# 180 of TensorE's fulfilled semaphore waits left out of a two-pass gated linear attention block

## The diff under test

Each helper of TensorE's program takes a list `seen` of semaphores, and leaves out its wait for these. The order of the work then names them call by call: 180 waits in all, among them 35 for v_ready, 33 for ki_ready, 29 for at_ready, 19 for qi_ready, 16 for ek_ready and 12 for osq_ready. In each case a wait that TensorE has passed earlier, or passes in the same piece of work, implies the one left out. Matmuls, their order and their increments stay, and so do the programs of the other engines. The bank of keep_clock(8) is written in another form, with the same 128 columns. The helpers not shown are changed in the same manner.

```diff
-            def project_z(kh):
+            def project_z(kh, *, seen=""):
 
                 g = group_of(kh)
                 n = layer(g)
                 if g == 0:
-                    pe.wait_ge(f_copied[kh], 2 * KS)
+                    if "f_copied" not in seen:
+                        pe.wait_ge(f_copied[kh], 2 * KS)
                 if g > 0:
-                    pe.wait_ge(f_loaded[g % NF], f_need(g))
+                    if "f_loaded" not in seen:
+                        pe.wait_ge(f_loaded[g % NF], f_need(g))
                 if kh == KH0 + NA:
-                    pe.wait_ge(f_copied[2], 2 * KS)
+                    if "f_copied" not in seen:
+                        pe.wait_ge(f_copied[2], 2 * KS)
                 if kh > 0:
-                    pe.wait_ge(gate_ready, kh)
+                    if "gate_ready" not in seen:
+                        pe.wait_ge(gate_ready, kh)
                 for j in range(TILES):
                     tok = tokens(kh)[:, j * P:(j + 1) * P]
                     nc.tensor.matmul(pGV[:, 0, j], tok, Whi[n][:, 0, :], start=True, stop=False)
                     last = nc.tensor.matmul(pGV[:, 0, j], tok, Wlo[n][:, 0, :], start=False, stop=True)
                 last.then_inc(z_done, 1)
 
...
-            def project_q(kh):
+            def project_q(kh, *, seen=""):
                 if kh > 0:
-                    pe.wait_ge(qi_ready, kh)
+                    if "qi_ready" not in seen:
+                        pe.wait_ge(qi_ready, kh)
                 project(pQ[:, 0:S // 2 if kh < KH0 else S], layer(group_of(kh)), queries(kh), "q").then_inc(q_done, 1)
 
...
-            def sum_gate(kh, r_before):
+            def sum_gate(kh, r_before, *, seen=""):
 
                 n = (kh >= KH0) + (kh >= KH0 + NA)
                 pe.wait_ge(gate_lo_ready, kh + 1)
                 if kh > 0:
-                    pe.wait_ge(ek_ready, kh)
+                    if "ek_ready" not in seen:
+                        pe.wait_ge(ek_ready, kh)
                 if r_before > 0:
-                    pe.wait_ge(r_raw_ready, r_before)
+                    if "r_raw_ready" not in seen:
+                        pe.wait_ge(r_raw_ready, r_before)
...
-            def attend_early(g):
+            def attend_early(g, *, seen=""):
                 kh, b = halves_of(g)[0], g - G0
                 m = masks_before(g, 0)
-                pe.wait_ge(at_ready, m + 1)
-                pe.wait_ge(v_ready, KH0 + 2 * (b + 1))
+                if "at_ready" not in seen:
+                    pe.wait_ge(at_ready, m + 1)
+                if "v_ready" not in seen:
+                    pe.wait_ge(v_ready, KH0 + 2 * (b + 1))
                 if ends_layer(g - 1):
-                    pe.wait_ge(o_r_ready, g)
+                    if "o_r_ready" not in seen:
+                        pe.wait_ge(o_r_ready, g)
                 else:
-                    pe.wait_ge(msln_ready, g)
+                    if "msln_ready" not in seen:
+                        pe.wait_ge(msln_ready, g)
...
-            mean_x(2); multiply_head(0, pHead[0]); keep_clock(8, pGV[:, 0].rearrange("p j a -> p (j a)")); project_z(0)
-            multiply_head(1, pHead[1]); multiply_gate(1, pO); project_v(0); var_x(2); project_z(1); project_v(1)
+            mean_x(2); multiply_head(0, pHead[0]); keep_clock(8, pGV[:, 0, 0]); project_z(0)
...
-            project_q(19); attend_early(9); project_v(19); project_z(21); project_r(10, 20); scores_early(10)
-            attend_early(10); project_z(22); project_v(20); project_q(21); scores_late(12, 0); mean_square(10)
-            sum_gate(21, 12); scores_late(12, 1); project_z(23); project_r(12, 22); project_k(21); attend_early(11)
-            project_v(21); sum_gate(22, 13); scores_late(13, 0); mean_square(11); project_q(22); project_v(22)
...
+            attend_early(10, seen="at_ready msln_ready v_ready"); project_z(22); project_v(20); project_q(21)
+            scores_late(12, 0, seen="at_ready ki_ready qi_ready"); mean_square(10, seen="osq_ready")
+            sum_gate(21, 12, seen="ek_ready"); scores_late(12, 1); project_z(23); project_r(12, 22)
+            project_k(21, seen="ki_ready"); attend_early(11, seen="at_ready msln_ready v_ready")
+            project_v(21, seen="v_ready"); sum_gate(22, 13, seen="ek_ready")
+            scores_late(13, 0, seen="at_ready qi_ready"); mean_square(11, seen="osq_ready")
```

More of the change, by code:

```diff
@@ L886, in project_z, with project_v @@
                 last.then_inc(z_done, 1)
-            def project_v(kh):
+            def project_v(kh, *, seen=""):
                 n = layer(group_of(kh))
                 if kh > 0:
-                    pe.wait_ge(v_ready, kh if kh < KH0 else 2 * kh - KH0)
+                    if "v_ready" not in seen:
+                        pe.wait_ge(v_ready, kh if kh < KH0 else 2 * kh - KH0)
                 for j in range(TILES):
@@ L901, in project, with project_k, project_r @@
                 return nc.tensor.matmul(to, Wlo[n][:, m, :], moving, start=False, stop=True)
-            def project_q(kh):
+            def project_q(kh, *, seen=""):
                 if kh > 0:
-                    pe.wait_ge(qi_ready, kh)
+                    if "qi_ready" not in seen:
+                        pe.wait_ge(qi_ready, kh)
                 project(pQ[:, 0:S // 2 if kh < KH0 else S], layer(group_of(kh)), queries(kh), "q").then_inc(q_done, 1)
-            def project_k(kh):
+            def project_k(kh, *, seen=""):
                 if kh > 0:
-                    pe.wait_ge(ki_ready, kh)
+                    if "ki_ready" not in seen:
+                        pe.wait_ge(ki_ready, kh)
                 project(pK, layer(group_of(kh)), tokens(kh), "k").then_inc(k_done, 1)
-            def project_r(g, c_before):
-                pe.wait_ge(ek_ready, c_before)
+            def project_r(g, c_before, *, seen=""):
+                if "ek_ready" not in seen:
+                    pe.wait_ge(ek_ready, c_before)
                 halves = halves_of(g)
@@ L933, in sum_gate, with scores0 @@
                 last.then_inc(c_done, 1)
-            def scores0(g, x):
+            def scores0(g, x, *, seen=""):
                 kh = 2 * g + x
@@ L940, in scores0 @@
                 else:
-                    pe.wait_ge(q_spread[g % 2], (g + 1) // 2 * (H * DMA))
-                pe.wait_ge(ki_ready, kh + 1)
+                    if "q_spread" not in seen:
+                        pe.wait_ge(q_spread[g % 2], (g + 1) // 2 * (H * DMA))
+                if "ki_ready" not in seen:
+                    pe.wait_ge(ki_ready, kh + 1)
                 if g > 0 and x == 0:
-                    pe.wait_ge(at_ready, 2 * g)
+                    if "at_ready" not in seen:
+                        pe.wait_ge(at_ready, 2 * g)
                 for line in range(2 * TILES):
@@ L952, in scores0, with attend0 @@
                 a.then_inc(a_done, 1)
-            def attend0(g, x):
+            def attend0(g, x, *, seen=""):
                 kh = 2 * g + x
-                pe.wait_ge(at_ready, 2 * g + 2)
-                pe.wait_ge(v_ready, kh + 1)
+                if "at_ready" not in seen:
+                    pe.wait_ge(at_ready, 2 * g + 2)
+                if "v_ready" not in seen:
+                    pe.wait_ge(v_ready, kh + 1)
                 if x == 0 and g > 0:
                     if ends_layer(g - 1):
-                        pe.wait_ge(o_r_ready, g)
+                        if "o_r_ready" not in seen:
+                            pe.wait_ge(o_r_ready, g)
                     else:
@@ L969, in attend0, with scores_early @@
                 o.then_inc(att_done, 1)
-            def scores_early(g):
+            def scores_early(g, *, seen=""):
                 kh = halves_of(g)[0]
                 keys = KI1[kh - KH0].rearrange("p (q s) -> p q s", q=QL)
-                pe.wait_ge(qi_ready, kh + 1)
-                pe.wait_ge(ki_ready, kh + 1)
-                pe.wait_ge(at_ready, masks_before(g, 0))
+                if "qi_ready" not in seen:
+                    pe.wait_ge(qi_ready, kh + 1)
+                if "ki_ready" not in seen:
+                    pe.wait_ge(ki_ready, kh + 1)
+                if "at_ready" not in seen:
+                    pe.wait_ge(at_ready, masks_before(g, 0))
                 for x in range(2):
@@ L989, in scores_early, with scores_late @@
                     a.then_inc(a_done if x == 1 else first_heads, 1)
-            def scores_late(g, x):
+            def scores_late(g, x, *, seen=""):
                 kh = halves_of(g)[0]
@@ L995, in scores_late @@
                 if x == 0:
-                    pe.wait_ge(qi_ready, kh + 1)
-                    pe.wait_ge(ki_ready, kh + 1)
-                pe.wait_ge(at_ready, masks_before(g, x))
+                    if "qi_ready" not in seen:
+                        pe.wait_ge(qi_ready, kh + 1)
+                    if "ki_ready" not in seen:
+                        pe.wait_ge(ki_ready, kh + 1)
+                if "at_ready" not in seen:
```

(133 more changed lines are left out.)

6 lines of the change are left out of this document (removed).

## What the kernel has to compute

```python
x = normal(4, 32, 128, 64)                       # B, C, T, Q, f32
def _gla(x, Wq, Wk, Wv, Wg1, Wg2, Wr, gn, Wo):   # x: N, L, 64
    q, k, v = x @ Wq * Dk ** -0.5, x @ Wk, x @ Wv
    gk = log_sigmoid(x @ Wg1 @ Wg2) / 32.0
    q, k, gk, v = (chunk(t) for t in (q, k, gk, v))        # N, nc, CS=32, H=4, dh=32
    gc = cumsum(gk, axis=2)
    A = tril(einsum('ncthd,ncshd->nchts', q * exp(gc), k * exp(-gc)))
    o_intra = einsum('nchts,ncshd->ncthd', A, v)
    # o_inter: a scan over the chunks that carries the state S, decayed by exp(gl)
    o = o_intra + o_inter
    o = o / sqrt(mean(o * o, -1) + EPS) * gn
    r = x @ Wr
    return (o * r * sigmoid(r)) @ Wo
def _forward(x, ...):
    u = layernorm_over_C(x)                      # sequences along Q
    y = deconv1d(_gla(unfold(u), intra...)) + x
    u = layernorm_over_C(y)                      # sequences along T
    return deconv1d(_gla(unfold(u), inter...)) + y
```

## The kernel as it stood

| what | before |
|---|---|
| time, median of 3 runs | 177.53 us (176.22 to 178.15) |
| the profiled execution's own time | 177.58 us |
| its span, slowest core (core 2) | 175.7 us |
| spans of the 8 cores | 171.2 to 175.7 us |
| mean granted TensorE clock | 0.978 (core 2) to 0.998 (core 4) |
| TensorE matmuls busy | 153.9 us (88%) |
| VectorE busy | 146.1 us (83%) |
| ScalarE busy | 138.7 us (79%) |
| GpSimd busy | 47.7 us (27%) |
| chain that ended last | TensorE 65%, ScalarE 14%, issue 11%, VectorE 6%, DMA 2% |

### One profiled run, no edit

The page is one execution under the profiler, slowest core; times in us unless marked ns, Lnnn a source line. Parts: engine busy times, 40 slices in busy tenths (PEclk is TensorE's granted clock), DMA queues, the critical chain, the costliest instruction groups (busy, mean ns, idle before and its releaser), DMA issues.

```text
span 175.7 us, 8118 instructions; the slowest of 8 cores (171.2 to 175.7 us)
## 1 busy us (share of the span) xinstructions
PE 153.9 (88%) x3410; PEld 108.5 (62%) x3410; DVE 146.1 (83%) x259; ACT 138.7 (79%) x267; POOL 47.7 (27%) x46
## 2 busy tenths in 40 slices
PE   1989888999899787999998688999999999998990
PEld 1557576776587655766655474766666776655750
DVE  5369898999999986999989739999799789886670
ACT  2289889999999786787896259999899979756850
POOL 6000024413235522255223000222142324213220
PEclk9999999999999999999999858999999999999998
DMA  6834541025454310202011221002121100000021
GB/s 136 215 130 135 95 83 46 11 63 91 75 94 80 68 28 9 60 0 52 17 28 43 39 48 29 6 7 40 16 32 20 18 4 4 6 6 4 4 81 46
DMA packets 27429, 8.64 MB, mean 49 GB/s; under 512 B 24512, under 2 KB 25504, under 8 KB 27392
## 3 DMA queue, kind: packets, MB, share of 16 engines
q1 hardware_dynamic: 26800, 7.41, 20.4%
q10 hardware_dynamic: 416, 0.35, 0.8%
q0 software_dynamic: 176, 0.35, 0.7%
HBM read 2.63 MB, written 0.52 MB: 18 GB/s over the span
## 4 chain that ended last, share of the span: by engine, by line
PE 65%; ACT 14%; issue 11%; DVE 6%; DMA 2%; ACTq 0%; DVEq 0%
PE pAO L1052 6%; PE pAO L967 5%; PE pAO L949 4%; PE pQK L900 4%; PE pAO L1005 4%; PE pGV L884 4%; PE pQK L901 4%; PE pC L931 3%; PE pGV L894 3%; PE pGV L885 3%; PE pAO L1043 2%; PE pGV L895 2%; PE pAO L986 2%; PE pC L932 2%; PE pAO L1025 2%
## 5 line engine op out<-in xcount | busy, mean ns | idle before, releaser
L387 POOL TENSOR_TENSOR gate_lo<-gate,gate_hi 128x512 f16<-128x512 f32 x22 | 26.7, 1214 | 83.2 <-DVE gate_hi L672 81.2
L397 POOL TENSOR_TENSOR og<-o_r,fac 128x512 f32<-128x512 f32 x14 | 18.4, 1314 | 37.0 <-ACT fac L532 21.2
L721 DVE TENSOR_TENSOR AT<-pAO,CONST 128x1024 f32<-128x1024 f32 x16 | 19.2, 1214 | 0.0
L445 ACT ACTIVATE gexp<-pGV 128x512 f32<-128x512 f32 x24 | 14.3, 598 | 5.9 <-PE pGV L885 5.5
L900 PE MATMUL pQK<-F,Whi 128*128 128x512 f16 (+1 forms) x48 | 16.6, 346 | 1.0 <-DVE QI L696 0.9
L665 DVE SCALAR_TENSOR_TENSOR gate<-pGV,gln 128x512 f32<-128x512 f32 x24 | 16.4, 685 | 1.0 <-ACT gln L465 0.8
L728 DVE TENSOR_TENSOR AT<-pAO,CONST 128x1024 f32<-128x1024 f32 x12 | 14.6, 1220 | 3.1 <-PE pAO L1005 3.1
L884 PE MATMUL pGV<-Whi,F 128*128 128x128 f16 x96 | 13.9, 223 | 3.1 <-DVE gate L665 1.2
L901 PE MATMUL pQK<-F,Wlo 128*128 128x512 f16 (+1 forms) x48 | 16.4, 344 | 0.0
L465 ACT ACTIVATE gln<-gcap 128x512 f32<-128x512 f32 x24 | 15.1, 631 | 0.7 <-DVE gcap L658 0.5
L885 PE MATMUL pGV<-Wlo,F 128*128 128x128 f16 x96 | 13.9, 223 | 1.5 <-issue 1.5
(11 more groups left out here) (161 smaller groups left out, 411.1 us busy)
## 6 DMA issues: line engine op xcount, KB each, us to landing
Qbd<-QI SPq DMA_DIRECT2D x28, 64.0 KB, 2.0
X<-in_x SPq DMA_DIRECT2D x4, 260.0 KB, 6.3
F<-U0hi SPq DMA_DIRECT2D x14, 64.0 KB, 2.4
F<-U0lo SPq DMA_DIRECT2D x14, 64.0 KB, 2.5
XRES<-in_xres SPq DMA_DIRECT2D x1, 512.0 KB, 3.9
F<-U SPq DMA_DIRECT2D x16, 32.0 KB, 2.0
F<-UL SPq DMA_DIRECT2D x12, 32.0 KB, 2.5
CONST<-in_const SPq DMA_DIRECT2D x1, 336.0 KB, 7.9
```

The source lines that it names most:

```text
L387: nc.gpsimd.tensor_tensor(gate_lo[kh % 2][:], gate[kh % 2][:], gate_hi[kh % 2][:], ALU.subtract).then_inc(gate_lo_ready, 1)
L397: nc.gpsimd.tensor_tensor(og[:, g % PG, :], o_r[g % 2][:], fac[:], ALU.mult).then_inc(og_ready, 1)
L721: nc.vector.tensor_tensor(to[:].rearrange("p (a w q) -> p a w q", w=2, q=OWN), pA[:, x, :].rearrange("p (a q) -> p a q", q=OWN).unsqueeze( ...
```

## A guess before measuring

The prediction took TensorE as the limit where most waits stand (busy 29.09 of 30.00 us, 110 to 140 us). Its terms summed to about 0.4 us off 177.53 us, so 177.1 us, range 175.3 to 178.3 us.

## On the chip

Faster: a run takes 1.0% less time than it did.

| what | before | after |
|---|---|---|
| time, median of 11 runs each | 177.52 us (175.92 to 178.55) | 175.41 us (174.45 to 178.18) |
| ratio after to before | | 0.9897, 95% interval 0.9857 to 0.9938 |
| profiled execution's own time | 177.58 us | 175.29 us |
| spans of the 8 cores | 171.2 to 175.7, mean 173.75 us | 170.9 to 173.5, mean 171.9 us |
| granted clock of the cores | 0.978 to 0.998 | 0.980 to 1.000 |

The change makes the kernel 1.0% faster, 2.1 us, or 1.85 us in the mean of the cores' spans. The clock takes no visible part: both profiles have cores at 0.98 and cores above 0.995.

A forecast was written before the change was run, and what follows sets the result against it.

The forecast's parts named there:

- A fulfilled wait is worked off while the array computes: In TensorE's queue: removing a wait already fulfilled moves nothing while the array still computes; starts keep their distance.
- A second wait behind a real release: Where TensorE has run dry, a second, fulfilled wait delays the start: some 20 places, 0.03 us each, at most 0.6 us.
- The idle times put down to issue: A few TensorE idle times, longest 1.5 us; a queue shorter by 180 entries shifts them either way by a fraction of a microsecond.
- VectorE would take up part of a gain: VectorE, busy 27.05 of 30 us between 110 and 140 us, would absorb part of any gain; no size given.
- The strongest way to the other side: Waits cost about 20 ns each in stretches of small matmuls, where nothing hides them; time 175.6 us.
- the 3.6 us: What would go if each of the 180 waits held TensorE's array up by 20 ns.

## Review

### Why the prediction was right in its range and wrong in its reason

The forecast was 177.1 us, 0.4 us off, most likely within 1%. The measured time is 175.41 us against 177.52 us, ratio 0.9897 (0.9857 to 0.9938): within the range of 175.3 to 178.3 us, but five times the gain, and on the edge of "faster by over 1%", which had a chance of 0.20. That the range held is luck: its lower part was there for waits that cost time, and they did not make the gain.

**A fulfilled wait is worked off while the array computes: right.** It was argued from starts that keep their distance whether two waits or one stand between. Over 1350 matmuls of the second pass, where 62 of the 180 waits were left out and no pause stands, the mean of the cores is 51.21 us before and 51.00 us after: 0.2 us in all, some 3 ns a wait. With only the first 62 waits left out, and these 62 kept, it is 51.19 us. From 64 attention matmuls to the next group, where the only wait between them was left out, it is 1.32 us before and 1.33 us after.

**A second wait behind a real release costs up to 0.6 us in all, and the sum of the forecast is 0.4 us: not contradicted.** Outside the pauses and the stage between the passes, the traces differ by -0.2 us in the second pass and by about 0.1 us or less, in either direction, in each of the rest. How much of it is such waits can't be told apart.

**The idle times put down to issue shift "in either direction, by a fraction of a microsecond": this is the step that failed.** The forecast had the right rows in hand, a pause of 1.5 us in the middle of a group that has no wait, and took it for noise to be moved about. It is the main cause. TensorE's instructions come in blocks of 256: the two pauses stand 256 places of its queue apart, and 0.44 MB of instructions came in 27 pieces for some 6900 places. Two limits of blocks fall at 59 and 65 us into work whose many small matmuls use up the instructions faster than they arrive; there TensorE stood 1.04 and 1.46 us (mean of the cores), and went on 1.3 to 1.5 us after the transfer of the next block had ended. The change took 22 instructions out ahead of the first and 26 ahead of the second, so the same limits fell 10 and 12 matmuls later, and the pauses became 0.59 and 0.56 us. That is 1.35 us of pause, and this stretch of 310 matmuls became 1.27 us shorter of 1.80 us in all. The forecast also counted a queue shorter by 180 entries. It was 69: most waits ride on another instruction.

The proof is in kernels that move the limits and little else. With all 180 waits left out, and 22 wait instructions put in front of the first matmul, the pauses went back to matmuls 840 and 967 at 0.99 and 1.34 us, and the time to 1.004 (0.999 to 1.009) of the kernel before: no gain left. With all waits kept and 24 fewer instructions at the start, the pauses moved as in the change, fell to 0.58 and 0.95 us, and the stretch became 0.71 us shorter; how much time that was worth could not be measured. With only the 62 waits ahead of and in the stretch left out, a third of them, the ratio was 0.991 (0.987 to 0.994), nearly the whole gain. The 22 instructions are not free of a price of their own: the first matmul started 0.2 us later, and the third pause, near 160 us, was twice as long. But in the profiles the two pauses make 1.2 of the 1.8 us between the mean spans of that kernel and the changed one, and these two costs make the other 0.6 us. The 1.4% between the timed ratios, 2.5 us, is not explained in full.

**VectorE would take up part of a gain: wrong.** After matmul 1105, just behind the stretch, the cores of the kernel after were 1.24 us ahead in the mean, and still 1.19 us at matmul 1360.

**The strongest way to the other side** was that waits cost about 20 ns each and half of the 3.6 us shows, giving 175.6 us (177.53 less 1.8 is 175.7). The time came out near it, by another way. With only the last 118 waits left out the ratio was 0.994 (0.988 to 0.999), which by itself would fit that reading. But only 0.24 us of the gain in its trace lie in the 1350 matmuls of the second pass, where about half of those waits stood. The rest lies near 160 us, where a pause of 0.67 us is gone, in the stage between the passes, where the clock differs, and in the stretch of the two pauses, where no wait was left out.

Open: why the second limit costs time at all. The work ahead of it takes 5.0 to 5.3 us, more than the 3.5 to 3.8 us that suffice at the first, and yet it is passed 5.8 to 6.4 us after the first. The transfer of the block that starts at it begins 3.9 us after the first limit is passed before the change, on every core, and 3.4 us after the change; at the first limit it is 0.9 us. In the two kernels without a second pause it begins after 1.3 and 1.9 us. So the late transfer makes this pause; the traces don't show what holds it back. The kernels whose queues are the same up to the pauses also tell how far one profile of each can be trusted: their pauses differ by 0.3 and 0.5 us in all, less than the 1.35 us by which the change shortened them. How much of the 0.3 us saved between the passes is the change, and how much the clock of single cores, is open too.

### What to carry to other kernels

When a profile shows an engine idle for "issue" inside a group that has no wait, count its instructions from one such pause to the next. If it is 256, or a multiple, that points to the supply of instructions, and a few instructions more or fewer far ahead test it: the pause must stay at its place in the queue and move to other work. Anything that changes the number of instructions ahead of it, even by 20, does the same. In such a kernel a small edit has to be judged with the pauses taken out of both times, and a remedy is a shift that puts the limit into slower work; here 24 places more took both pauses away. Fewer, larger instructions in the dense stretch should help too, but weren't tried. A wait that is already fulfilled was worth some 3 ns here while the array was busy.

### What was not expected of the hardware

- TensorE's instructions can be the limit in the middle of a kernel without branches. At one place, from one block limit to the next took 3.5 to 3.8 us in six kernels whose work for it was 2.8 to 3.3 us. There the transfer of the next block began 0.7 to 1.1 us after the limit ahead of it was passed, and TensorE went on 1.3 to 1.4 us after the transfer's end. The Trainium skill (Runtime: NRT & Kernel Launch, section Instruction fetch mechanics) has the blocks of 256 instructions and holds their fetch to be mostly hidden; in these traces it is exposed.
- 64 small matmuls of 64 columns with their loads, 128 instructions, start within 1.10 us. Two such groups would use up a whole block in 2.2 us, an estimate from that row, in less time than any block took here.
- Separate wait instructions in a row follow each other every 0.106 us, though each is recorded with 0.051 us. 42 of them delayed the first matmul from 3.6 to 6.3 us. One such instruction holds two waits, and a weight load holds one.
- A f32 matmul of this kernel is two loads and two matmuls in the queue: the 8 clock-keeping matmuls took 32 places, and two of 512 columns in their stead took 8, 24 places fewer in the trace.
